# Softmax attention whose high and low score operands are made in SBUF instead of through DRAM

## The diff under test

- The stores of the pieces to DRAM and the loads back are gone, and so are the bf16 pieces.
- The projections of queries and keys for a group use weight columns that stand four times, so that each head fills 32 rows: 4 copies of its 8 rows. VectorE adds the bias and keeps in each copy either the part that rounds to fp32r or the rest (`split`), so that 32 rows hold all four products of high and low parts. A score matmul takes 32 rows of fp32r, and the four heads of a unit stand in four different row ranges.
- The projections of the next group run as 16 chunks of 128 columns between the units of this one (`side_work`); in the last group the rows of the modulation take their place, with the gated weights on VectorE.
- The scores use two double banks in turn instead of three, since the third holds the projections.
- The groups are written out one after another, once for each value of the flag, where two loop passes of four groups stood.
- The load of the up weights waits for the last normalised sums instead of the last scores.

```diff
-PIECES = 3
-KR = PIECES * PIECES * DH
-KM = KR + PIECES
-KD = PIECES * DH
-KX = (2 * PIECES - 1) * DH
+HI, LO = 0, 1
+PAIRS = 4
+CHUNK = 128
...
-    q_scr = nc.dram_tensor("q_pieces", [NG, KD + PIECES, HG * S], BF16, kind="Internal").ap()
-    k_scr = nc.dram_tensor("k_pieces", [NG, KX + PIECES, HG * S], BF16, kind="Internal").ap()
...
+        with ExitStack() as attention:
+            def early(name, shape, dt=F32R):
+                return attention.enter_context(nc.sbuf_tensor(name, shape, dt))
+            QP, KP = ([early(f"{n}_parts{k}", [P, S]) for k in range(2)] for n in "qk")
+            part = [early(f"part{n}", [P, HALF])[:, :] for n in range(2)]
+            PV_hi, PV_lo = (early(f"sums_part{i}", [P, HALF])[:, :] for i in range(2))
+            maxes = early("maxes", [P, HG * BT, 32], F32)
+            minus_max = early("minus_max", [P, S], F32)
...
-        Kb = R3[:, 0:HG * S].bitcast(BF16).rearrange("p (n t) -> p n t", n=2)
-        Qb = R3[:, HG * S:2 * HG * S].bitcast(BF16).rearrange("p (n t) -> p n t", n=2)
...
-            def load_products(g, k, signal):
-                for turn in range(PIECES):
-                    at = slice(turn * KD, (turn + 1) * KD)
-                    sp.dma_start(Kb[at, k, :], k_scr[g, turn * DH:turn * DH + KD, :].rearrange("g r t -> (g r) t"))\
-                      .then_inc(signal, 16)
-                    sp.dma_start(Qb[at, k, :], q_scr[g, 0:KD, :].rearrange("g r t -> (g r) t")).then_inc(signal, 16)
-            def load_max_rows(g, k, signal):
-                sp.dma_start(Kb[KR:KM, k, :], k_scr[g, KX:KX + PIECES, :].rearrange("g r t -> (g r) t")).then_inc(signal, 16)
-                sp.dma_start(Qb[KR:KM, k, :], q_scr[g, KD:KD + PIECES, :].rearrange("g r t -> (g r) t")).then_inc(signal, 16)
...
-            for b in range(B):
-                for n, scr in enumerate((q_scr, k_scr)):
-                    sp.wait_ge(s_pc, 2 * b + n + 1)
-                    for at in range((PIECES, 2 * PIECES - 1)[n]):
-                        sp.dma_start(scr[b * GB:(b + 1) * GB, at * DH:(at + 1) * DH, :]
-                                     .rearrange("g d (h t) -> g (d h) t", h=HG),
-                                     pieces[:, b, n, at % PIECES, :]).then_inc(s_scr[b], 16)
-                sp.wait_ge(s_scr[b], 16 * (2 * (b == 0) + 3 * PIECES - 1))
-                if b == 0:
-                    for k in range(2):
-                        load_products(slice(k, k + 1), k, s_kqm[k])
-                        load_max_rows(slice(k, k + 1), k, s_kqx[k])
...
+            sp.wait_ge(s_at, 2 * NG)
...
-            def first_piece(b, n):
+            def squares(b, n):
                 act.wait_ge((s_qmm, s_kmm)[n], b + 1)
-                bias = vecs[:, V_BQ0 + n:V_BQ0 + n + 1]
-                act.activation(pieces[:, b, n, 0, :], SAB[n][:, :], ACT.Identity, bias=bias)
-                if b:
-                    act.wait_ge(s_nb, 2 * n + 2)
-                act.activation(SQ[:, n, :], SAB[n][:, :], ACT.Square, bias=bias).then_inc(s_sq, 1)
+                act.activation(SQ[:, b, n, :], SAB[n][:, :], ACT.Square, bias=vecs[:, V_BQ0 + n:V_BQ0 + n + 1]).then_inc(s_sq, 1)
...
-            act.sem_inc(s_ex, 3)
-            with act.Fori(0, NG // GI) as i:
-                for v in range(GI * ATT_UNITS):
-                    n = i * (GI * ATT_UNITS) + v
-                    for pair in range(2):
-                        act.wait_ge(s_st, n * 2 + (pair + 1))
-                        act.wait_ge(s_pv, n + 1)
-                        act.activation(PR[:, v % 4, 2 * pair:2 * pair + 2, :], SAB[(2 * v + pair) % 3][:, :].rearrange("p (h t) -> p h t", h=2),
-                                       ACT.Exp, scale=SCALE).then_inc(s_ex, 1)
+            squares(1, 1)
+            for n in range(UNITS):
+                for pair in range(2):
+                    act.wait_ge(s_st, n * 2 + (pair + 1))
+                    if pair == 0 and n >= 4:
+                        act.wait_ge(s_pv, n - 3)
+                    act.activation(PR[:, n % 4, 2 * pair:2 * pair + 2, :], SAB[pair][:, :].rearrange("p (h t) -> p h t", h=2),
+                                   ACT.Exp, scale=SCALE).then_inc(s_ex, 1)
...
-            def later_pieces(b, n):
-                dve.wait_ge(s_sq, 2 * b + n + 1)
-                z = qk32[:, b, n, :]
-                stt(out=z, in0=SAB[n][:, :], scalar=vecs[:, V_BQ0 + n:V_BQ0 + n + 1], in1=pieces[:, b, n, 0, :],
-                    op0=ALU.add, op1=ALU.subtract).then_inc(s_qk, 1)
-                dve.wait_ge(s_qk, 2 * b + n + 1)
-                link(copy(pieces[:, b, n, 1, :], z))
-                tt(pieces[:, b, n, 2, :], z, pieces[:, b, n, 1, :], ALU.subtract).then_inc(s_pc, 1)
+            def split(n, g, half, buf, products, first, ready, j):
+                at = slice(half * HALF, (half + 1) * HALF)
+                bias = vecs[:, V_BR + n * GB + g % GB:V_BR + n * GB + g % GB + 1]
+                dve.wait_ge(products, j + 1)
+                if j >= 2:
+                    dve.wait_ge(ready, j - 1)
+                ts(part[n], (B6, B7)[n][:, :], bias, vecs[:, V_LOW + n:V_LOW + n + 1], ALU.add, ALU.mult).then_inc(first, 1)
+                dve.wait_ge(first, j + 1)
+                stt(out=(QP, KP)[n][buf][:, at], in0=(B6, B7)[n][:, :], scalar=bias, in1=part[n].bitcast(F32),
+                    op0=ALU.add, op1=ALU.subtract).then_inc(ready, 1)
...
+            copy(sel_r, den_sel).then_inc(s_sel, 1)
+            values(0)
+            first_parts(0)
+            first_parts(1)
+            values(1)
             for b in range(B):
-                later_pieces(b, 0)
-                later_pieces(b, 1)
-                values(b)
-                for n in range(2):
-                    for half in range(2):
-                        dve.wait_ge(s_nb, (2 * b + n) * 2 + half + 1)
-                        dve.tensor_reduce(norms[:, b, n, half:half + 1], (B6, B7)[half][0:HEADS, :], AX.X,
-                                          ALU.max).then_inc(s_nr, 1)
...
+            def take_sums(r):
+                qh = r % 2
+                dve.wait_ge(s_pv, (r + 1) * BT)
+                copy(PV_sb[:, qh, :], (B4, B5)[qh][:, :]).then_inc(s_pve, 1)
+                dve.wait_ge(s_pve, r + 1)
+                copy(PV_hi, PV_sb[:, qh, :]).then_inc(s_ph, 1)
+                dve.wait_ge(s_ph, r + 1)
+                tt(PV_lo, PV_sb[:, qh, :], PV_hi.bitcast(F32), ALU.subtract).then_inc(s_pl, 1)
+            def normalise_sums(r):
+                g, qh = divmod(r, 2)
+                dve.wait_ge(s_den, r + 1)
+                dve.reciprocal(den_r[:, :], (B4, B5)[qh][:, :]).then_inc(s_denr, 1)
+                dve.wait_ge(s_denr, r + 1)
+                tt(At[:, g, qh * HALF:(qh + 1) * HALF], PV_sb[:, qh, :], den_r[:, :], ALU.mult).then_inc(s_at, 1)
+            def parts(g, half, n):
+                split(n, g, half, g % 2, s_pj, s_pa, s_pk, 4 * g + 2 * half + n)
+            def mod_rows(kind):
+                dve.wait_ge(s_rk, kind + 1)
+                copy(gmod[:, :, kind].rearrange("p l b d -> p l (b d)"),
+                     (B6, B7)[kind % 2][:, :].rearrange("p (l w) -> p l w", l=2)).then_inc(s_rc, 1)
...
+            for g in range(NG):
+                if g:
+                    take_sums(2 * g - 1)
+                if g + 1 < NG:
+                    parts(g + 1, 0, 0)
+                    if g:
+                        normalise_sums(2 * g - 1)
+                    parts(g + 1, 0, 1)
+                    take_sums(2 * g)
+                    parts(g + 1, 1, 0)
+                    parts(g + 1, 1, 1)
+                else:
+                    mod_rows(0)
+                    normalise_sums(2 * g - 1)
+                    mod_rows(1)
+                    gated_weights()
+                    take_sums(2 * g)
+                    mod_rows(2)
+                    mod_rows(3)
+                    dve.wait_ge(s_rc, 4)
+                    scales = gmod[:, :, 2].rearrange("p l b d -> p l (b d)")
+                    ts(scales, scales, 1.0, None, ALU.add).then_inc(s_rows, 1)
+                normalise_sums(2 * g)
+            take_sums(2 * NG - 1)
+            normalise_sums(2 * NG - 1)
...
+            def project_part(g, half, n, lo, hi):
+                b, at = g // GB, half * HALF
+                if n == 0:
+                    return mm(B6[:, lo:hi], wqr[:, g % GB, :], hT[:, b * S + at + lo:b * S + at + hi], start=True, stop=True)
+                return mm(B7[:, lo:hi], lowrank[:, (2 + g % GB) * P:(3 + g % GB) * P], lat[b][:, at + lo:at + hi],
+                          start=True, stop=True)
...
+            keys(0)
+            values(0)
             pe.wait_ge(s_ht, 2)
-            norms_of(0)
+            for n in range(2):
+                project_part(0, 0, n, 0, HALF).then_inc(s_pj, 1)
+            queries(1)
             latent(1)
-            queries(1)
-            keys_values(1)
-            norms_of(1)
+            for n in range(2):
```

(202 more changed lines are left out.)

227 lines of the change are left out of this document (69 added, 158 removed).

## What the kernel has to compute

```python
h = _layernorm(x, axis=-1) * (1 + ca) + sa
...
q = (x @ Wq + bq).reshape(B, S, H, Dh)          # B = 2, S = 1024, H = 16, Dh = 8; x is h here
latent = x @ Wl + bl                            # width 32
k = (latent @ Wk + bk).reshape(B, S, H, Dh)
v = (latent @ Wv + bv).reshape(B, S, H, Dh)
scores = jnp.einsum('bihd,bjhd->bhij', q, k) * SCALE
attn = jax.nn.softmax(scores, axis=-1)
out = jnp.einsum('bhij,bjhd->bihd', attn, v).reshape(B, S, D)
out = out @ Wo + bo
...
x = x + ga * out
```

## Baseline

| what | value |
|---|---|
| measured time, median of 3 runs | 832.68 us (829.77 to 833.36) |
| span of the profiled execution | 821.1 us |
| PE (TensorE matmul) busy | 661.3 us, 81% |
| ACT (ScalarE) busy | 421.1 us, 51% |
| DVE (VectorE) busy | 379.7 us, 46% |
| chain that ended last, by engine | PE 67%, DVE 13%, DMA 6%, SPq 4%, ACT 4%, issue 4% |

### Its profile

How to read it: one execution, slowest core, us unless ns; L and a number is a source line. 1 busy time by engine, 2 the same in 40 slices (tenths; PEclk the granted TensorE clock), 3 DMA queues, 4 the chain that set the end, 5 groups by cost and what they waited for, 6 DMA issues and landing times.

```text
span 821.1 us, 11806 instructions
## 1 busy us (share of the span) xinstructions
PE 661.3 (81%) x3731; PEld 349.6 (43%) x3732; DVE 379.7 (46%) x782; ACT 421.1 (51%) x535; POOL 216.4 (26%) x190
## 2 busy tenths in 40 slices
PE   5770299999969999998488999995387799998940
PEld 3330022222212222227365667664267666776730
DVE  4653003433340433345585887773845581422205
ACT  2320299999959999991222333332351334444422
POOL 4000000000000000000435666552400433777733
PEclk9885599999979999999658999998588689999985
DMA  5145102022020211007701111112700000111123
GB/s 205 45 113 109 60 1 61 1 62 61 1 63 1 61 24 38 1 1 308 255 1 33 42 41 43 38 38 63 264 1 1 27 26 23 50 52 52 52 77 101
DMA packets 28630, 51.21 MB, mean 62 GB/s; under 512 B 3928, under 2 KB 20352, under 8 KB 25664
## 3 DMA queue, kind: packets, MB, share of 16 engines
q1 hardware_dynamic: 23584, 40.27, 16.4%
q0 software_dynamic: 4992, 10.23, 4.2%
HBM read 37.64 MB, written 12.85 MB: 61 GB/s over the span
## 4 chain that ended last, share of the span: by engine, by line
PE 67%; DVE 13%; DMA 6%; SPq 4%; ACT 4%; issue 4%; DVEq 0%; POOL 0%; ACTq 0%
PE bank L1240 15%; PE bank L1227 15%; PE bank L1311 12%; PE bank L1319 8%; PE bank L1328 4%; DMA k_pieces<-R 3%; SPq L332 3%; PE bank L1254 2%; DVE XN L702 2%; DMA R<-mixture_out 1%; PE bank L1117 1%; DVE R L931 1%; ACT R L554 1%; PE bank L1299 1%; ACT hT L499 1%
## 5 line engine op out<-in xcount | busy, mean ns | idle before, releaser
L554 ACT ACTIVATE R<-bank 128x1024 f32<-128x1024 f32 x256 | 247.9, 1021 | 14.3 <-PE bank L1227 11.3
L1227 PE MATMUL bank<-R 75*128 75x512 bf16 x512 | 137.4, 393 | 40.3 <-SPq L363 35.9
L1240 PE MATMUL bank<-R 128*32 128x512 f32 x1024 | 138.1, 612 | 1.4 <-ACT R L554 1.4
L1311 PE MATMUL bank<-R 128*128 x234 | 117.1, 610 | 9.1 <-DVE R L958 4.7
L1227 PEld LDWEIGHTS bank<-R 75*128 75x128 bf16 x512 | 40.4, 99 | 172.5 <-ACT R L554 92.2
L1319 PEld LDWEIGHTS bank<-R 128*128 128x128 f32 x624 | 79.3, 192 | 44.1 <-issue 43.8
L477 POOL DMA_INDIRECT mixture_out<-R,dst_i x78 | 79.1, 1014 | 72.0 <-DVE R L980 62.8
L823 DVE RECIPROCAL R<-bank 128x512 f32<-128x512 f32 x16 | 53.7, 3358 | 94.4 <-PE bank L1216 94.4
L1319 PE MATMUL bank<-R 128*128 x624 | 84.1, 278 | 3.6 <-ACT R L580 3.1
L453 POOL DMA_INDIRECT R<-mixture_in,tok_i x78 | 76.1, 976 | 33.1 <-issue 21.0
L580 ACT ACTIVATE R<-bank 128x512 f32<-128x512 f32 x78 | 46.5, 596 | 57.1 <-PE bank L1328 57.1
(11 more groups left out here) (215 smaller groups left out, 747.0 us busy)
## 6 DMA issues: line engine op xcount, KB each, us to landing
R<-k_pieces SPq DMA_DIRECT2D x24, 192.0 KB
R<-q_pieces SPq DMA_DIRECT2D x24, 192.0 KB
R<-up_dram SPq DMA_DIRECT2D x4, 1024.0 KB, 8.3
R<-hb_dram SPq DMA_DIRECT2D x4, 1024.0 KB, 7.7
R<-mixture_out SPq DMA_DIRECT2D x8, 512.0 KB, 6.4
R<-exp_dram SPq DMA_DIRECT2D x4, 1024.0 KB, 9.9
k_pieces<-R SPq DMA_DIRECT2D x10, 256.0 KB
R<-down_dram SPq DMA_DIRECT2D x1, 2048.0 KB, 15.8
```

The costliest lines, as they stand in the source:

```text
L554: act.activation(PR[:, v % 4, 2 * pair:2 * pair + 2, :], SAB[(2 * v + pair) % 3][:, :].rearrange("p (h t) -> p h t", h=2), ACT.Exp, scale= ...
L1227: last = mm(SAB[n % 3][:, (h % 2) * HALF:(h % 2 + 1) * HALF], Kb[0:KM, k % 2, h * S + kt * P:h * S + (kt + 1) * P], Qb[0:KM, k % 2, h * S ...
L1240: last = mm((B4, B5)[qh][32 * h:32 * h + 32, :], Vg[:, k % 2, kt, h, :], PR[:, u % 4, h, :], start=(kt == 0), stop=(kt == BT - 1))
L1311: mm(bank, XgT[:, k % RING, :], up[:, bass.ds(e, 1), n * FF:(n + 1) * FF].rearrange("p e w -> p (e w)"), start=True, stop=True).then_inc(( ...
```

## A guess before measuring

The prediction took the DRAM round trip to bound the attention's start and ScalarE's exponentials to be its floor, with TensorE nearly full too. Its sum was 832.7 - 44 (start) - 14 (attention), about 775 us, range 756 to 803 us.

## On the chip

The kernel now needs 4.1% less time.

The changed kernel takes 792.36 us (median of 4 runs, 792.2 to 793.53) against 831.22 us before (820.67 to 833.36): a ratio of 0.9588, 95% interval 0.9542 to 0.9635. The profiled execution has a span of 791.7 us against 821.1 us. It is 29.4 us shorter, less than the medians' 38.9 us, because the profiled execution of the kernel before was near the low end of that kernel's times; those of the changed kernel lie within 1.3 us.

A forecast was written before the change was run, and what follows sets the result against it.

The forecast's parts named there:

- its two terms: Whole kernel: 44 us saved at the attention's start and 14 us in the attention, taken from 832.7 us.
- The start: Before the first score matmul: removing the DRAM round trip moves TensorE's start from 97.05 to an estimated 53 us, saving 44.
- The attention: From start to output projection: 264 us instead of 277.7 us, 14 us less.
- the floor: In the attention: ScalarE's exponentials, busy for 247.9 us, stay the lower bound on its length.
- add some waits: Scores in the attention: two banks instead of three add waits, given no size of their own within the 264 us.
- The joint of the two loop passes: Between the attention's two loop passes: the time lost there goes, given no size of its own.
- the rest lies at the joint: Of the attention's 277.7 us, what is not 247.9 us of exponentials or 14.3 us of ScalarE waits lies there.
- the overlap of four heads: Score matmuls: four heads in four row ranges may overlap, which would pay for the projections in between; no size given.
- The strongest: Way to end slower: sums no longer overlap exponentials, attention 386 us, kernel about 897 us; slower in all has chance 0.03.
- The milder one: Case short of the strongest: scores do not overlap, attention 290 us or so, kernel near 800 us; no separate chance.

## Afterwards

### Why the prediction was right in direction and range, and wrong in one of its two terms

**The main cause.** The change made the kernel faster because the attention no longer waits for its operands to go to DRAM and come back: the first score matmul starts at 54.7 us instead of 97.05 us. With the old pieces, stores and loads kept and only the stores of the second batch put behind the start of the first groups, the old kernel took 804.41 us instead of 828.81 us (ratio 0.9754, 0.9672 to 0.9835), about six tenths of what the change gained (792.36 us, ratio 0.9588, 0.9542 to 0.9635). In that run the first score started at 74.5 us. The other 19.8 us up to 54.7 us came with the rest of the round trip, the first batch's stores, the loads and the pieces, which no run took apart.

**The start was forecast well.** The prediction took 53 us for the start and 44 us of gain; measured were 54.7 us and 42.4 us. It had worked out 61.1 us, the old start less the 35.9 us wait on the queue, and took 8 us more off without a term for each, so that the close hit is in part luck. About 5 us of the new prologue is time between the last operation on the flag (49.49 us, 0.14 us long) and the first matmul, in which the profile shows no releaser, and which the prediction did not have. The jump over the code for the other value of the flag lies in it; whether it is the cause was not tried.

**The attention was forecast with the wrong sign.** The prediction said that the exponentials set the floor, that three banks falling to two "add some waits", and took 264 us, 14 us less than before. Measured were 291.6 us, 13.8 us more. With 264 us for the attention the time would have been near 765 us; that the measured 792.36 us lies in the range of 756 to 803 us owes more to the range than to the sum. The joint of the two loop passes did go, as forecast, and gave 9.2 us; the prediction's "the rest lies at the joint" comes to 15.5 us. But each group of 16 units became 2.8 us longer, 35.4 us instead of 32.6.

The step that failed is the floor. The prediction took ScalarE's exponentials as what sets the pace, though its own rows gave TensorE 275.5 of the 277.7 us (137.4 of scores and 138.1 of sums). It let the overlap of four heads pay for the projections, and put two banks instead of three at "some waits". Two runs price both. With the projections and their splits left out for all groups but the first, a group took 33.0 us, so they cost 2.4 us; with three score banks in turn as well it took 30.4 us, so the missing bank costs 2.6 us. Together they are 5.0 us a group, and eight groups make 40 us, against the 2.2 us a group (32.6 to 30.4) by which the new scores are shorter when they have neither price to pay.

**Why a bank costs so much.** The prediction had the overlap of heads in their row ranges as a possibility, and it is real: four heads that start together are followed by the sums after 0.43 us, and two alone after the same 0.43 us, where the four bf16 matmuls before took 0.97 us. But four can start together only when both double banks are free. With two banks in all, the second pair waits until ScalarE has read its bank, and so TensorE spends the 0.43 us twice on a unit's scores. In the changed kernel four heads started together in 21 of 128 units, without the projections in 17, and with three banks and no projections in 112. For the same matmuls a group then takes about 31 us of TensorE's time with two banks and about 26 us with three, an estimate from its busy shares (37.53 and 33.78 of 40 us, in groups of 33.0 and 30.4 us). So after the change TensorE is nearly full again, 37.85 of 40 us against 40.00 before, and the exponentials wait for it: inside the attention ScalarE's wait for scores went from 11.3 us, the joint left out, to 42.6 us, while TensorE's own wait for ScalarE, directly ahead of scores, was 13.7 us. With the projections left out ScalarE's wait was 23.3 us, with three banks as well 8.0 us.

**The floor was too high, too.** The prediction took the exponentials' busy time, 247.9 us, as the floor. With three banks most of them start 0.904 us after the one before, and a record of 1.02 us or more overlaps the next one; at that rate 256 of them need 231 us. Before the change ScalarE was not the bound: TensorE's 1.97 us for a unit was.

**The ways to be slower.** The strongest, that sums and exponentials no longer overlap and the attention takes 386 us, did not happen: a unit became 0.2 us longer on average (35.4 against 32.6 us in 16 units), not the 1 us of its sums. The milder one, that scores do not overlap, "290 us or so" and 800 us in all, came close to the 291.6 us and 792.36 us measured. Its condition holds by half: the heads of a pair do overlap, and the two pairs of a unit mostly do not.

**What the order of the projections is worth.** With the projections put between the two score pairs of a unit a group took 34.9 us instead of 35.4, and the kernel 792.97 us, no gain. TensorE was busy for 39.62 of 40 us there: the projections filled its wait for the second pair, and the work of the parted pairs was left. The 4 us that eight groups would gain are not in the time; in the profiled execution the first group ran longer at half clock and took 4.6 us more. Three banks with the projections in place were not tried, since the third double bank holds the projections; the two prices added give a group of 32.8 us, no less than the old 32.6.

**What stays open.** The medians differ by 38.9 us, the profiled executions by 29.4 us. The other 9.5 us lie in executions of the kernel before that were not profiled; its times ran from 820.67 to 833.84 us. Among its seven later executions the slowest had the lowest mean granted clock (833.84 us at 0.872) and the fastest the highest (823.48 us at 0.888); the changed kernel's four had 0.905 to 0.911. What made the clock differ between executions of one kernel was not looked into. The 2.4 us of the projections hold their splits on VectorE as well, and the bank was priced without projections only.

### What to carry to other kernels

Before rewriting a round trip through DRAM, look at which transfer ends the wait: here it was the stores of a batch that the waiting work did not use, and moving them gave about six tenths of the gain. Add up each engine's own time before one of them is called the floor: here TensorE had 275.5 of 277.7 us. Count a PSUM bank taken from a rotation between two engines as a cost of its own: here, without projections, a group took 30.4 us with three double banks and 33.0 us with two, and the missing bank made TensorE's time longer for the same matmuls. For matmuls of 32 rows, ask not only whether they can overlap but whether their banks come free at the same time.

### What the runs showed of the hardware

Four fp32r matmuls of 32 rows and 512 columns in four row ranges can start within 0.05 us of each other and together take the time of two: the sums follow 0.43 us after the last start in both cases. Exponentials of 128 x 1024 out of PSUM are recorded with 1.02 us or more each but start every 0.904 us when nothing holds them back, so records of one engine overlap and their mean is not their rate. TensorE's clock rose at different times after like pauses: ahead of the attention it was idle for some 6 us in the changed kernel and in the run with the projections between the pairs, and both started it at half clock, 1.2 GHz. The changed kernel, with its first score at 54.7 us, was at a mean of 0.69 from 55 to 70 us and at full clock from 70 to 85 us; the other, with its first score at 51.3 us and TensorE busy throughout, was at 0.50 from 55 to 70 us and at 0.89 from 70 to 85 us. Its first group took 4.6 us longer.
